# Attention values as 32-column stationaries in four column tiles

## The edit

The values become the stationary operand, 32 columns for each of the four heads of a group, placed in four column tiles of TensorE (output partitions 32r to 32r+31 for head r). The transposed weights stream: both query tiles (256 columns) against the first key tile, the second query tile (128 columns) against the second. One call does the four heads of a sequence, so it covers two units. ScalarE copies the result from PSUM to the new tile o_t, TensorE transposes it back in two pieces, and VectorE divides four heads and both query tiles at once. p_t has four buffers in place of two. The transposes back of one sequence and its division stand in the next even step. TensorE's loop over the first three groups is written out; the loops of ScalarE and VectorE stay. The transfer of the first experts still waits for the last division, counted by sequences now.

```diff
-        spare = sb("spare", [P, 2 * GH * T - (TB * XW - C)], where=a1)
-        SR, TR = 4, 2
+        spare = sb("spare", [P, 2 * GH * T - (TB * XW - C) - (2 * 6 * P + C + 8)], where=a1)
+        SR, TR = 4, 4
...
-        rsum = sb("rsum", [P, TR, 4], where=a1)
+        rsum = sb("rsum", [P, 2, TB * GH], where=a1)
+        o_t = sb("o_t", [P, N], where=a1)
...
-            def values(g, u):
-
-                b, pair = u // 2, u % 2
-                pe.wait_ge(s_pta, g * UN + u + 1)
-                pe.wait_ge(s_ptv, g * UN + u + 1)
-                pe.wait_ge(s_at, g * UN + u + 1)
-                for i in range(2):
-                    first = (2 * pair + i) * HD
-                    for qt in range(TB):
-                        blocks = [(i, 0)] if qt == 0 else [(2 + 2 * i, 0), (3 + 2 * i, 1)]
-                        o = (2 * qt + i) * P
-                        last = products(pe, ps[:, 6, o:o + P],
-                                        [(p_t[:, u % TR, blk * P:(blk + 1) * P],
-                                          v_sb[:, TB * b + kt, ds(g * GH * HD + first, P)]) for blk, kt in blocks])
+            def values(g, b):
+
+                pe.wait_ge(s_pta, g * UN + 2 * b + 2)
+                pe.wait_ge(s_ptv, g * UN + 2 * b + 2)
+                pe.wait_ge(s_at, g * B + b + 1)
+                for kt in range(TB):
+                    for r in range(GH):
+                        weights = p_t[:, (2 * b + r // 2) % TR, :].rearrange("p (k w) -> p k w", w=P)
+                        blocks = slice(r % 2, 3 + 2 * (r % 2), 2 + r % 2) if kt == 0 else slice(3 + 2 * (r % 2), 4 + 2 * (r % 2))
+                        first = (g * GH + r) * HD
+                        last = pe.matmul(ps[STR * r:STR * r + STR, 6, kt * P:N], v_sb[:, TB * b + kt, first:first + STR],
+                                         weights[:, blocks, :], start=kt == 0, stop=kt == 1, skip_group_check=True)
                 last.then_inc(s_pv, 1)
+
+            def values_back(g, b):
+                pe.wait_ge(s_oev, g * B + b + 1)
+                for qt in range(TB):
+                    last = pe.transpose(ps[:, 6, N + qt * P:N + (qt + 1) * P], o_t[:, qt * P:(qt + 1) * P], ident[:, :])
+                last.then_inc(s_otr, 1)
...
+                    if u % 2 == 0 and g * UN + u > 0:
+                        values_back(*divmod((g * UN + u) // 2 - 1, B))
...
-                    values(g, u)
+                    if u % 2:
+                        values(g, u // 2)
...
-            with pe.Fori(0, G - 1) as g:
+            for g in range(G - 1):
                 group(g)
...
+            def values_out(g, b):
+                act.wait_ge(s_pv, g * B + b + 1)
+                act.activation(o_t[:, :], ps[:, 6, 0:N], ACT.Copy).then_inc(s_oev, 1)
...
+                    if u % 2:
+                        values_out(g, u // 2)
...
-            def normalise(g, u):
-                b, pair = u // 2, u % 2
-                dve.wait_ge(s_pv, g * UN + u + 1)
-                o = ps[:, 6, :].rearrange("p (q h d) -> p q h d", q=TB, h=2)
-                dve.reciprocal(rsum[:, u % TR, :].rearrange("p (q h) -> p q h", q=TB), o[:, :, :, D]).then_inc(s_rs, 1)
-                dve.wait_ge(s_rs, g * UN + u + 1)
-                for qt in range(TB):
-                    last = dve.tensor_tensor(
-                        attn[:, TB * b + qt, ds(g * GH * D + pair * 2 * D, 2 * D)].rearrange("p (h d) -> p h d", d=D),
-                        o[:, qt, :, 0:D],
-                        rsum[:, u % TR, 2 * qt:2 * qt + 2].unsqueeze(2).to_broadcast([P, 2, D]), ALU.mult)
-                last.then_inc(s_at, 1)
+            def normalise(g, b):
+                dve.wait_ge(s_otr, g * B + b + 1)
+                o = ps[:, 6, N:2 * N].rearrange("p (q h d) -> p q h d", q=TB, h=GH)
+                dve.reciprocal(rsum[:, b % 2, :].rearrange("p (q h) -> p q h", q=TB), o[:, :, :, D]).then_inc(s_rs, 1)
+                dve.wait_ge(s_rs, g * B + b + 1)
+                dve.tensor_tensor(
+                    attn[:, TB * b:TB * b + TB, ds(g * GH * D, GH * D)].rearrange("p q (h d) -> p q h d", d=D),
+                    o[:, :, :, 0:D],
+                    rsum[:, b % 2, :].rearrange("p (q h) -> p q h", q=TB).unsqueeze(3).to_broadcast([P, TB, GH, D]),
+                    ALU.mult).then_inc(s_at, 1)
...
+                    if u % 2 == 0 and u > 0:
+                        normalise(g, u // 2 - 1)
...
-                    normalise(g, u)
+                    if u == UN - 1:
+                        normalise(g, B - 1)
```

More of the change, by code:

```diff
@@ L269, in adaln_block_kernel @@
         s_pv = sem("s_pv")
+        s_oev = sem("s_oev")
+        s_otr = sem("s_otr")
         s_rs = sem("s_rs")
@@ L393, in _ @@
             load_shared(sp, 0)
-            sp.wait_ge(s_at, 1 + G * UN)
+            sp.wait_ge(s_at, 1 + G * B)
             sp.wait_ge(s_zero, 16 * (G * TB + 2))
@@ L645, in attention_to_channels @@
         def attention_to_channels(pe, b):
-            pe.wait_ge(s_at, 1 + (G - 1) * UN + UN // B * (b + 1))
+            pe.wait_ge(s_at, 1 + (G - 1) * B + b + 1)
             if b == 0:
@@ L855, in _ @@
             group(G - 1, last=True)
-            pe.wait_ge(s_at, 1 + G * UN)
+            values_back(G - 1, B - 1)
+            pe.wait_ge(s_at, 1 + G * B)
             for b in range(2, B):
```

## What the kernel has to compute

```python
scores = jnp.einsum('bhqd,bhkd->bhqk', q, k) * SCALE
scores = jnp.where(mask[None, None], NEG_INF, scores)
attn = jax.nn.softmax(scores, axis=-1)
out = jnp.einsum('bhqk,bhkd->bhqd', attn, v)
out = out.transpose(0, 2, 1, 3).reshape(B, N, C)
return out @ Wo.T + bo
```

## The kernel as it stood

| | us |
|---|---|
| median of three runs (range) | 434.61 (432.62 to 437.21) |
| the profiled execution's time | 434.09 |
| its span in the profile | 432.3 |
| PE busy | 388.8 (90%) |
| PEld (weight loads) busy | 349.9 (81%) |
| DVE busy | 311.7 (72%) |
| ACT busy | 231.2 (53%) |

### One profiled run, no edit

The page is one execution under the profiler, slowest core; times in us unless marked ns, Lnnn a source line. Parts: engine busy times, 40 slices in busy tenths (PEclk is TensorE's granted clock), DMA queues, the critical chain, the costliest instruction groups (busy, mean ns, idle before and its releaser), DMA issues.

```text
span 432.3 us, 9002 instructions
## 1 busy us (share of the span) xinstructions
PE 388.8 (90%) x2904; PEld 349.9 (81%) x2904; DVE 311.7 (72%) x929; ACT 231.2 (53%) x500; POOL 110.9 (26%) x124
## 2 busy tenths in 40 slices
PE   2598899999999879999989998999999999999950
PEld 2485788888889767788868888999999999999950
DVE  3958778767868688825795357788888888888830
ACT  1255467556757335347432347666666666666620
POOL 5312351000000010100007615043434343433332
PEclk9999999999999999999999999999999999999995
DMA  8310530550000069198507233632324242323262
GB/s 267 158 51 1 146 104 0 181 210 0 0 0 2 2 222 387 35 360 341 214 0 267 89 65 61 102 61 49 61 49 63 49 70 49 71 40 71 36 146 26
DMA packets 21990, 44.34 MB, mean 103 GB/s; under 512 B 5340, under 2 KB 17884, under 8 KB 20672
## 3 DMA queue, kind: packets, MB, share of 16 engines
q1 hardware_dynamic: 14720, 32.22, 21.3%
q0 software_dynamic: 6832, 11.33, 14.4%
q10 hardware_dynamic: 416, 0.53, 0.3%
HBM read 33.48 MB, written 11.63 MB: 104 GB/s over the span
## 4 chain that ended last, share of the span: by engine, by line
PE 64%; DVE 19%; issue 5%; ACT 5%; DMA 2%; POOL 2%; ACTq 1%; POOLq 0%; DVEq 0%
PE ps L627 55%; PE ps L796 4%; PE ps L783 3%; DVE p_sb L1276 2%; ACT w_hi L1173 2%; DVE w_lo L1590 2%; POOL acc L553 1%; DMA wmod_first<-in_wmod 1%; DVE act_lo L1536 1%; DVE act_f L1522 1%; ACT q_sub L1038 1%; PE ps L911 1%; DMA gate_rows<-rows_dram,of_slot 1%; DVE p_t L1286 1%; DVE v_sb L1333 1%
## 5 line engine op out<-in xcount | busy, mean ns | idle before, releaser
L1590 DVE TENSOR_TENSOR w_lo<-w_raw,w_hi 128x768 fp32r<-128x768 f32 x72 | 68.9, 958 | 10.9 <-ACT w_hi L1173 8.3
L553 POOL DMA_INDIRECT acc<-y_out,of_slot x23 | 36.7, 1596 | 93.1 <-DVE y_out L1603 90.7
L1173 ACT ACTIVATE w_hi<-w_raw 128x768 fp32r x72 | 60.3, 837 | 0.0
L1047 ACT ACTIVATE p_sb<-p_sb,nmax 128x256 f32<-128x256 f32 (+1 forms) x128 | 47.5, 443 | 10.8 <-DVE nmax L1282 10.8
L1171 ACT ACTIVATE r_f<-ps 128x256 f32<-128x256 f32 (+1 forms) x75 | 25.1, 334 | 47.0 <-PE ps L627 44.7
L627 PE MATMUL ps<-v_sb,p_t 128*128 (+1 forms) x384 | 48.8, 277 | 0.0
L627 PE MATMUL ps<-xt_hi,w_hi 128*128 128x256 f32 x160 | 47.6, 297 | 0.8
L627 PEld LDWEIGHTS ps<-v_sb,p_t 128*128 128x128 f32 x384 | 45.4, 192 | 0.7 <-issue 0.2
L627 PE MATMUL ps<-xt_hi,w_lo 128*128 128x256 f32 x160 | 45.3, 283 | 0.0
L627 PE MATMUL ps<-xt_lo,w_hi 128*128 128x256 f32 x160 | 45.2, 283 | 0.0
L1276 DVE CUSTOM_DVE_ANT_0 p_sb<-ps,mask 128x256 f32<-128x256 f32 (+1 forms) x128 | 38.0, 352 | 3.1 <-PE ps L783 1.3
(11 more groups left out here) (243 smaller groups left out, 1020.0 us busy)
## 6 DMA issues: line engine op xcount, KB each, us to landing
w_raw<-in_experts SPq DMA_DIRECT2D x8, 1920.0 KB, 11.8
w_raw<-in_shared SPq DMA_DIRECT2D x2, 1920.0 KB, 8.9
slots_x<-zeros SPq DMA_DIRECT2D x8, 260.0 KB, 2.9
xg<-slots_x SPq DMA_DIRECT2D x8, 256.0 KB, 2.8
x_all<-in_x SPq DMA_DIRECT2D x4, 256.0 KB, 4.5
wmod_rest<-in_wmod SPq DMA_DIRECT2D x1, 1024.0 KB, 6.6
acc<-x_all SPq DMA_DIRECT2D x4, 256.0 KB, 13.0
acc<-y_shared POOLq DMA_DIRECT2D x1, 1024.0 KB
```

Of the source, the lines that this page charges most:

```text
L553: pool.indirect_dma_start(acc[:, :], bass.IndirectOffsetOnAxis(ap=of_slot[:, block, AT_TOKEN - C:AT_TOKEN - C + 1].bitcast(i32), axis=0), ...
L1047: last = act.activation(w, w, ACT.Exp, scale=SCALE, bias=nmax[:, u % SR, 2 * qt + i:2 * qt + i + 1])
L1173: act.activation(w_hi[:, tile, :], next_weights(2, eid, tile), ACT.Copy).then_inc(s_wh, 1)
L1590: dve.tensor_tensor(w_lo[:, tile, :], next_weights(2, eid, tile), w_hi[:, tile, :].bitcast(fp32), ALU.subtract).then_inc(s_wlo, 1)
```

## A guess before measuring

TensorE set the attention stage's pace; after the change, hand-overs between three engines at 19 to 21 us would give 24 us a group instead of 28, saving 4 us four times, 16 us: 419 us, range 410 to 436.

## Measured

The edit saved 0.9% of the run time.

The changed kernel takes 0.991 of the time of the kernel before (95% interval 0.9885 to 0.9935): against its 434.6 us that is 3.9 us less. The forecast was 16 us less. The executions of the changed kernel scatter more, from 428.28 to 438.86 us where the kernel before has 432.6 to 437.21 us. The ratios here leave out every execution more than 1.5% above the fastest of its kernel, which are nine of the changed kernel's 20 (435.06 to 438.86 us) and none of the kernel before, so that the medians of all, 433.62 and 434.6 us, lie closer together.

What follows compares the result with a forecast made beforehand.

Steps and rivals of the forecast that it cites:

- TensorE set the pace before: Attention stage, 70 to 98 us: TensorE busy 27.36 of 28.00 us, against 20.34 for VectorE and 17.14 for ScalarE.
- four column tiles stream side by side: Value products in attention: 1,536 columns in four column tiles take a quarter of 2.82 us, about 0.7, with switching 0.85.
- The strongest other outcome: Value products: column tiles stream one after the other, keep 2.82 us, plus 16 times 0.3 us; about 440 us; slower 0.18.
- The transposes back were put at 0.27 us: TensorE in attention: two added transposes at 0.80/6 us, 0.27 us in all.
- Less work on TensorE: Attention stage: TensorE loses about 1.7 us for each of 16 batch-groups, 27 us if nothing else bound.
- the three engines would come to about 19 to 21 us each of work in a group: Attention group: TensorE about 21 us, ScalarE 19, VectorE gives back some 2 of its 20.34.
- a group of 24 us: Attention stage: with hand-overs between three engines at 19 to 21 us, 24 instead of 28 us; 4 saved, four times.
- TensorE's own work: Attention group: TensorE comes to about 21 us of the 28 us a group had.

## Looking back

### Why the prediction was wrong

The main cause: the change made TensorE wait more often, and behind some of those waits the chip granted it 1.2 GHz instead of 2.4, so that work which the change had not touched became slower. The profiled execution of the changed kernel spent 34 us at the lower clock (mean clock 0.960 over 428.3 us), about 11 of them at the end, where TensorE has no work left; the one before spent 10 us, all of them at that end. With idle products in TensorE's waits, which only keep it busy, the same kernel took 0.976 of the time before instead of 0.991: 424.3 us against 430.7. So holding the clock gave back 6.4 us (about 4 to 9 us by the two intervals).

That TensorE set the pace before was right: it was busy 27.36 of 28 us in the middle of the attention stage.

That four column tiles stream side by side was right, and its size too. I had put the value products of a sequence at 0.85 us, and they took 0.79 us at the full clock, where they had been 2.82 us. The strongest other outcome, tiles one after the other with about 440 us, did not occur. The transposes back were put at 0.27 us; they took 0.37 us on the chain of waits. Less work on TensorE: for 4 sequences in each of 4 groups of heads, 16 times (2.82 - 0.79 - 0.37), 26.6 us, against 27 forecast.

That the three engines would come to about 19 to 21 us each of work in a group was right for VectorE and ScalarE: 19.96 and 19.82 us in 28 us.

What failed is the last step, a group of 24 us, 4 us less than before, which gave 16 us over four groups. It had no term for the clock: it took every duration of TensorE from a kernel in which TensorE was hardly ever idle in this stage, and set them beside engines for which TensorE would have to wait. Transposes and values, counted at 0.80 and 0.85 us and taking 0.85 and 0.79 us at the full clock, took 1.51 and 1.44 us where the chain of waits went through them behind TensorE's waits of 0.84 us for VectorE's copy of the weights (and one of 2.73 us). In the attention stage such pieces on the chain came to about 6.6 us over their duration at the full clock: 2.4 us in the first slow stretch at 43.8 us, which also held a projection (2.65 for 1.60 us), then 1.55, 1.36 and 1.31 us.

The clock is 6.4 of the 12 us that were missing. The rest is the size of the hand-overs. Read by ScalarE's computing of the low part of q, which comes twice in a group (every second start is given here), a group took 29.0 us before (53.30, 82.33 and 111.29 us), not the 28 us of the window that I took for it; 27.6 us after (53.23, 80.96, 108.42); and 26.6 us with the clock held (51.99, 79.14, 105.23), not 24. So with the clock held a group saved 2.4 us, where 4 were forecast. TensorE's own work was put too low as well: with the clock held it was busy 26.96 us of 28, of which 22 idle products of 0.115 us are 2.5; the 24.4 us that are left are about 23 us for a group of 26.6, where I had 21. What keeps the last 2.6 us in a group was not isolated. VectorE's copy of the weights is a part of it: with 128 of its 384 columns copied, and idle products in TensorE's waits (too many of them in both kernels that are compared), the kernel took 1% less. VectorE's wait for ScalarE's part of k, which itself waits for TensorE's projection, is the largest that VectorE has left in the stage, but it has hardly grown: 11.3 us in six times with the clock held, 8.3 us before.

That the hand-over alone ate the gain is refuted: the kernel with the idle products has every hand-over of the changed kernel and took 6.4 us less. Nor did the clock alone: with it held the kernel saves 10.3 us, not 16. Shortening VectorE's copy without holding the clock gave a median of 430.5 us in four executions, against 433.6 us for all executions of the changed kernel, and in the profiled one the granted clock of 98 to 126 us went from 0.94 to 0.88, so that part of what VectorE saved went into a slower TensorE. And with idle products in fewer of the waits six of seven executions took 429.84 to 433.37 us at clocks of 0.965 to 0.974, above those of the changed kernel (0.944 to 0.964); why these won so little stays open.

### What to carry to other kernels

When a change takes work off TensorE where it was hardly ever idle, read its granted clock in each stage afterwards, beside the busy time: durations read at the full clock did not hold here once it had to wait, and a faster product can pay for itself with slower neighbours. The same piece at two durations in the chain of waits is the sign. To find out what the clock costs, put idle products into the waits, sized by their measured duration; if the time falls although work was added, and the slow pieces become short by as much, the clock was it, and useful work moved into those waits is what to look for next.

### What the runs showed of the hardware that was not expected

- Short waits were enough: three times in one execution the pieces became slow behind waits of 0.29 and 0.84 us, 2 us apart, and not behind waits of 1.47 and 1.42 us. The Trainium skill's page "TensorE: Matmul & The Clock Gate", section "What's actually happening", says that the clock is set by how busy TensorE has recently been; that agrees with idle products bringing it to 1.00 in the attention stage.
- The same wait can go either way. In the shared experts TensorE waits 1.77 us for VectorE in the changed kernel and 1.76 us before; the clock stayed at 1.00 before, and after it was 0.92 in the 20 us that follow. Even a part that was not changed can come to run at the lower clock, and executions of one kernel differ: 428.28 us at 0.964 and 434.56 us at 0.952.
- A product of 128 columns with its own weight load took 0.115 us here when many stood in a row (22 of them stood on TensorE for 2.67 us, the end of the last one included), not the 0.07 us by which the idle products were first counted: they outlasted the waits, and the kernel gained nothing.
